# Thirty-two ordered copies into one list: VectorE alone, or VectorE and ScalarE in turn

**Profile.** One profiled execution on the slowest core, in us unless ns is written; L12 is line 12 of the kernel. 1 busy time (PEld: TensorE's weight loads), 2 busy tenths in 40 slices (PEclk: granted clock), 3 DMA queues, 4 the chain that ended last, 5 costly groups with the idle time before them and its releaser, 6 DMA issues.

```text
span 1944.9 us, 32031 instructions
## 1 busy us (share of the span) xinstructions
PE 1321.6 (68%) x8487; PEld 864.1 (44%) x8487; DVE 1463.0 (75%) x3539; ACT 681.5 (35%) x1336; POOL 846.8 (44%) x909
## 2 busy tenths in 40 slices
PE   4799992045556555553687766449998897767777
PEld 3566661034445444452464444345555791111111
DVE  5899995168888888887678888872224627999998
ACT  3666620000000000000567777330000207777676
POOL 0000004277776777750056666400000306887855
PEclk9899995555555555555798889769998797988889
DMA  4899933042121111142113222300000300222211
GB/s 132 281 313 314 328 106 49 9 90 49 50 49 44 49 50 49 50 56 75 50 38 70 48 46 58 111 1 1 1 1 1 104 5 13 42 44 55 44 46 42
DMA packets 123048, 144.03 MB, mean 74 GB/s; under 512 B 20978, under 2 KB 106291, under 8 KB 122553
## 3 DMA queue, kind: packets, MB, share of 16 engines
q1 hardware_dynamic: 97120, 92.56, 15.2%
q0 software_dynamic: 25824, 50.18, 11.7%
HBM read 125.00 MB, written 17.66 MB: 73 GB/s over the span
## 4 chain that ended last, share of the span: by engine, by line
PE 31%; DVE 24%; issue 20%; POOL 8%; DVEq 8%; DMA 6%; ACT 1%; SPq 0%; ACTq 0%; POOLq 0%
PE ps L988 9%; PE ps L580 9%; POOL arena L659 4%; PE ps L1043 4%; PE ps L1155 3%; DVE arena L1790 3%; DVEq L1458 3%; PE ps L1003 3%; DVE arena L1836 3%; DMA arena<-unit_rows,arena 3%; DVE arena L1796 2%; DVE ps L1450 2%; POOL sorted_lists L615 2%; POOL small L722 1%; DVEq L1576 1%
## 5 line engine op out<-in xcount | busy, mean ns | idle before, releaser
L1043 PE MATMUL ps<-ident_bf,arena 128*128 128x128 bf16 x2272 | 267.2, 312 | 246.9 <-DVE small L1450 213.1
L1043 PEld LDWEIGHTS ps<-ident_bf,arena 128*128 128x128 bf16 x2272 | 230.1, 146 | 284.3 <-DVE small L1450 249.9
L638 POOL DMA_INDIRECT arena<-v_table,index_now x320 | 306.3, 957 | 99.2 <-issue 67.4
L1182 PE MATMUL ps<-arena 128*65 128x512 f32 x384 | 208.3, 669 | 45.8 <-DVE arena L1796 45.6
L988 PE MATMUL ps<-arena,adj 128*128 128x385 bf16 x1024 | 212.1, 330 | 9.8 <-DVEq L1239 9.8
L714 POOL DMA_INDIRECT arena<-head_rows,arena x144 | 178.5, 1239 | 63.5 <-issue 35.3
L659 POOL DMA_INDIRECT arena<-unit_rows,arena x144 | 139.2, 967 | 119.2 <-DVE arena L1603 43.0
L1280 DVE MAX8 arena<-ps 128x8 f32<-128x512 f32 x256 | 177.1, 692 | 9.7 <-PE ps L1003 6.9
L1450 DVE CUSTOM_DVE_ANT_0 ps<-arena,ps,small 128x2048 f32<-128x2048 f32 x71 | 167.2, 2355 | 17.1 <-issue 13.2
L1450 DVE CUSTOM_DVE_ANT_0 ps<-arena,ps 128x2048 f32<-128x2048 f32 x71 | 163.1, 2296 | 19.1 <-PE ps L1043 12.6
L580 PE MATMUL ps<-arena,adj 128*128 128x384 bf16 x1024 | 170.3, 328 | 6.8 <-DVEq L1702 6.8
(11 more groups left out here) (271 smaller groups left out, 2364.9 us busy)
## 6 DMA issues: line engine op xcount, KB each, us to landing
arena<-adj_t SPq DMA_DIRECT2D x128, 512.0 KB, 5.3
arena<-v_table,index_now POOLq DMA_INDIRECT x320, 2.5
x_rows<-arena SPq DMA_DIRECT2D x2, 2048.0 KB, 11.5
arena<-unit_rows,arena POOLq DMA_INDIRECT x144, 2.6
arena<-head_rows,arena POOLq DMA_INDIRECT x144, 3.2
head_rows<-arena SPq DMA_DIRECT2D x1, 2112.0 KB, 6.8
unit_rows<-arena SPq DMA_DIRECT2D x1, 2096.0 KB, 6.6
v_table<-arena POOLq DMA_DIRECT2D x32, 64.0 KB, 4.8
```

Source lines behind the costliest of these rows:

```text
L638: pool.indirect_dma_start(gathered[:, s % SLOTS, :], None, table, bass.IndirectOffsetOnAxis(index_now[:, s:s + 1].bitcast(U32), 0)).then_i ...
L1043: ins = nc.tensor.matmul(ps[:, 4 * half + t // 4, (t % 4) * P:(t % 4 + 1) * P], column[:, tt:tt + 1].to_broadcast([P, P]), ident_bf[:], st ...
L1182: ins = nc.tensor.matmul(ps[0:FH + 1, 4 + b * 2 + h, :], cp[:, t, h, :], work3[w][:, h, :], start=(t == 0), stop=(t == T - 1))
```

**Old kernel.**

| what | value |
|---|---|
| median of 3 runs | 1949.18 us (1947.85 to 1949.65) |
| the profiled execution's own time | 1946.48 us |
| its span | 1944.9 us |
| span from 365 to 390 us, in which the copies lie: VectorE busy | 6.08 us of 25.00 |
| the same: ScalarE, GpSimd busy, DMA share | 0.00, 0.00, 0.00 |
| the same: TensorE busy, granted clock | 0.28 us, 0.50 |
| VectorE, TensorE busy over the span | 75%, 68% |

**Computes.**

```python
def _graph_pool(out, adj):
    neg = jnp.finfo(out.dtype).min
    def body(_, adj_blk):
        masked = jnp.where(adj_blk[:, :, None] != 0, out[None, :, :], neg)
        return (None, jnp.max(masked, axis=1))
    _, blocks = jax.lax.scan(body, None, adj.reshape(N // BLOCK, BLOCK, N))
    return blocks.reshape(N, out.shape[-1])

x = x + _graph_pool(jnp.maximum(adj @ (h @ weight) + bias, 0.0), adj)
```

**Patch.** VectorE copies the tiles 0, 2, 4, ... and ScalarE the tiles 1, 3, 5, .... A semaphore `spread` counts the copies, and each copy waits until all before it are counted. Each engine loads its own column numbers. One more step of `listed`, named `spread`, tells ScalarE that `control` and `sorted_rows` are there.

```diff
-LISTED = {... ('member', 'pos', 'lists', 'turns', 'word_id', 'passed', 'flat', 'rows_flip', 'control')}
+LISTED = {... ('member', 'pos', 'lists', 'turns', 'word_id', 'passed', 'spread', 'flat', 'rows_flip', 'control')}
...
+            act.wait_ge(sem("listed"), LISTED["spread"])
+            for i in range(1, T, 2):
+                at = act.value_load(control[0:1, 0, i:i + 1], min_val=0, max_val=(T - 1) * KEEP)
+                act.wait_ge(sem("spread"), i)
+                nc.scalar.activation(flat[:, bass.ds(at, KEEP)], sorted_rows.bitcast(I16)[:, i, 0:KEEP], ACT.Copy
+                                     ).then_inc(sem("spread"), 1)
             act.wait_ge(sem("rows_in"), 32)
...
-            for i in range(T):
+            c.wait(dve)
+            nc.vector.memset(zero_col, 0.0).then_inc(sem("listed"), 1)
+            for i in range(0, T, 2):
                 at = dve.value_load(control[0:1, 0, i:i + 1], min_val=0, max_val=(T - 1) * KEEP)
-                c.wait(dve)
-                c.up(nc.vector.tensor_copy(flat[:, bass.ds(at, KEEP)], sorted_rows.bitcast(I16)[:, i, 0:KEEP]))
-            c.wait(dve)
+                if i:
+                    dve.wait_ge(sem("spread"), i)
+                nc.vector.tensor_copy(flat[:, bass.ds(at, KEEP)], sorted_rows.bitcast(I16)[:, i, 0:KEEP]
+                                      ).then_inc(sem("spread"), 1)
+            dve.wait_ge(sem("spread"), T)
             nc.vector.memset(zero_col, 0.0).then_inc(sem("listed"), 1)
```

More of the change, by code:

```diff
@@ L105, in sb @@
             return ctx.enter_context(nc.sbuf_tensor(name, shape, dt))
-        LISTED = {x: k + 1 for k, x in enumerate(('member', 'pos', 'lists', 'turns', 'word_id', 'passed', 'flat', 'rows_flip', 'control'))}
+        LISTED = {x: k + 1 for k, x in enumerate(('member', 'pos', 'lists', 'turns', 'word_id', 'passed', 'spread', 'flat', 'rows_flip', 'control'))}
         MADE = {x: k + 1 for k, x in enumerate(('ident', 'key_col', 'tri', 'ids', 'turn_of'))}
```

**Outcome.** The kernel needs nearly the same time, 0.37% less.

| | before | after |
|---|---|---|
| median of 20 runs | 1950.36 us | 1947.39 us |
| lowest, highest | 1947.85, 1964.41 us | 1946.11, 1949.97 us |
| ratio after to before, 95% interval | | 0.9963 (0.9947 to 0.9978) |
| profiled execution: its time, its span | 1946.48, 1944.9 us | 1948.65, 1947.0 us |
| granted TensorE clock, mean of the span | 0.774 | 0.778 |

By this ratio the kernel is faster by 0.37%; the two medians alone differ by 0.15%. The reason is that the 20 runs of before stand in two groups: 14 of them at 1947.85 to 1951.91 us (median 1949.5) and 6 at 1961.47 to 1964.41 us (median 1961.8). The 20 of after stand in one group, 2.1 us under the lower and 14.4 us under the upper of these.

A forecast was written before the change was run, and what follows sets the result against it. A serial string on VectorE, no engine's throughput, was taken to bound the copies. Sixteen pairs at 0.90 us, 14.4 us, plus 0.2 against 25.0 save about 10 us, less 1 for collisions: 1940 us, between 1935 and 1947.

The forecast's parts named there:

- A serial string on VectorE bounds the place, and the whole stretch lies on the path: At the 32 copies: VectorE's loads and copies, one every 0.78 us, bound a stretch of about 25 us while GpSimd idles.
- A pair of copies costs 0.90 us, the stretch shrinks by 10 us: VectorE's and ScalarE's copies plus two crossings, 0.90 us; sixteen pairs 14.4 us, memset and wait 0.2, against 25.0 us.
- two crossings of 0.23 us: Between VectorE's and ScalarE's copies: each handover estimated at 0.23 us, from one of 0.43 us that included register arithmetic twice.
- a piece of 0.19 us in the chain of waits: Behind a VectorE copy's start at 370.93: taken as the load of the next column number, from 371.29, lasting 0.19 us.
- VectorE's own cycle of load, arithmetic and check: VectorE's own cycle per copy, 0.78 us, was held to fit inside the pair's 0.90 us.
- The strongest way to the other side: At the copies: full 0.43 us crossings and ScalarE's costly address and load make a pair 1.5 us; no gain, 1949 us.
- All that follows moves forward as a block, and the gain reaches the end nearly whole, less 1 us for small collisions: After the copies: all later work waits for their end, so about 10 us reaches the end, less 1 us.
- a gain of over 0.2%: Whole kernel: faster by over 0.2%, chance 0.76; within 0.2%, chance 0.20; slower by over 0.2%, chance 0.04.

**Why the prediction was half right: the saving was there, and a later collision ate it.**

**The main cause of the measured outcome.** The change saves 12 us in the copies, and most of it is lost some 860 us later. There GpSimd issues 20 indirect stores while VectorE comes to one large two-input addition (128x3968 fp8, 17.9 us) on the diagonal of the adjacency matrix. A store that GpSimd begins while this runs is kept out until it ends: 17.70 us instead of 0.97 in the profiled execution of the changed kernel, and VectorE then idles 14.25 us for a load that waits for the store. That this meeting is the cause was shown by taking it away and by forcing it. With the addition cut into eight, the changed kernel took 1936.0 to 1937.2 us in 4 of 6 runs; with VectorE made to wait for the stores, 1938.3 to 1940.7 us in all 6; unchanged, 1946.1 to 1950.0 us in all 20. Why two of the six runs with the cut took 1946.5 and 1947.6 us is open.

The kernel before suffers the same collision in part of its runs: 6 of its 20 took 1961.5 to 1964.4 us, the others 1947.9 to 1951.9. With the addition cut, all 12 took 1949.0 to 1952.6 us; with the last two stores forced into the addition, all 10 took 1960.5 to 1964.2 us. No run of the unchanged kernel's upper group was profiled, so that these are collisions is concluded from those two. So the measured ratio of 0.9963 mixes two comparisons: 2 us against the runs of before that escape the collision, 14 us against those that do not. With the addition cut in both kernels the difference of medians is 14.1 us (1936.75 against 1950.83), or 14.5 us without the two slow runs of after. With VectorE made to wait for the stores in the changed kernel, it is 11.9 us against the three undisturbed runs of before on the same chip (1938.76 against 1950.62). The saving of 12 us in the copies lies between these.

**A serial string on VectorE bounds the place, and the whole stretch lies on the path: right.** GpSimd waited 29.08 us for VectorE before and 16.97 after.

**A pair of copies costs 0.90 us, the stretch shrinks by 10 us: right in kind, a little too dear.** The prediction added up two copies (0.18 and 0.26 us) and two crossings of 0.23 us from one engine to the other. A pair took 0.76 us, and the stretch shrank by 12.1 us; ScalarE's copy took 0.23 us. From VectorE's copy to ScalarE's the crossing was 0.13 to 0.15 us; on the way back nothing is seen of it, because VectorE's next copy is held by its own load and register work until 0.20 to 0.23 us after ScalarE's has ended. The prediction also took a piece of 0.19 us in the chain of waits for the load itself. It was the register arithmetic behind the load; the load of 0.30 us had begun 0.02 us after the copy's start. VectorE's own cycle of load, arithmetic and check, 0.76 us, is the bound of a pair; the prediction had named this cycle (0.78 us) and held it to fit inside the longer sum. The strongest way to the other side, crossings of 0.43 us on a path of 1.5 us a pair, did not occur.

**All that follows moves forward as a block, and the gain reaches the end nearly whole, less 1 us for small collisions: this step failed.** The later program did not move as a block. In the two profiles, GpSimd's stores had moved forward by 7.6 us (first store at 1214.38 instead of 1221.96), and VectorE's addition by 10.1, so they passed over each other by 2.5 us. In the kernel before the last store had won by 0.07 us. In place of the 1 us taken off for collisions, this one cost 14.4 us (from 10.1 ahead to 4.4 behind), of which 2.3 came back by the end: the profiled span is 2.1 us longer than before. That the lead had shrunk from 12.7 to 10.1 us ahead of the collision should not be read as a loss. The addition begins at 1247.7, 1249.1 and 1252.3 us in three profiles of kernels with the old copies and at 1236.9 to 1237.8 in three with the new, so one profile can be off by several us there.

**Where the 2.5 us come from.** After the change VectorE ran without a stop from the second layer into the addition. Before it, VectorE stood still for 2.57 us there, behind a branch that jumps over code. The change shortens VectorE's program by 79 instructions: 16 copies of five instructions each, less one memset. With 79 instructions put in at a place where VectorE idles, the stop came back (2.36 us), 5 of 12 runs fell to 1936.9 to 1939.4 us, and the other 7 took 1947.7 to 1953.1. So moving code alone took some 9 us off this kernel's time (1938.7 against 1947.4), in a run-to-run lottery. A fetch of code fits, as in all four profiles with such a stop a packet of the queue named instruction starts 0.5 to 0.6 us into it. That it is VectorE's packet is not shown. The Trainium skill ("Runtime: NRT & Kernel Launch", section Instruction fetch mechanics) says that each engine streams its program ahead in blocks and that a taken branch to a target outside the blocks it holds must fetch it first; the stops of 2.57 and 2.36 us and their coming and going with the program's length agree with it.

**What keeps the store out.** The runs show that a store waits out the VectorE operation that it meets, and ends 0.4 to 0.9 us behind it: 17.70, 18.12 and 18.69 us for the whole addition, 2.66 us for a piece of 2.4. The profiles separate the operations by what they read. Of the stores in all profiles, 32 began 0.07 to 0.52 us behind the start of a short VectorE operation with two SBUF inputs, and all took 1.03 to 1.45 us; 25 began 0.05 to 0.58 us behind one that took an input from PSUM, and none took over 0.97 us. The Trainium skill ("SBUF — State Buffer", section SBUF: two separate sides) describes a pair of SBUF ports which VectorE and GpSimd share as "an exclusive lock, not a bandwidth split", held for the whole instruction by whoever starts first. By the same section of the Trainium skill, a VectorE operation with two SBUF inputs takes it only against a GpSimd operation that reads SBUF. The trace agrees: the addition has two SBUF inputs, the stores take their rows and row numbers from SBUF, and the order of start decides. A store 0.07 us ahead of the addition took 0.97 us, one 0.12 us behind it took 18.69. No run here looks at the port itself.

The predicted 1940 us is 7.4 us below the median of 1947.39, which lies just above the top of the range (1947). The forecast of a gain of over 0.2% came true by luck: the 0.37% comes from the 6 runs of before that collided. Against the median of the other 14 the gain is 2.1 us, or 0.11%.

**What to carry to other kernels.**

When an early saving moves one engine against another, look in the rest of the trace for places where a GpSimd-issued DMA stands within a few microseconds of a long VectorE operation with two SBUF inputs: keep such an operation short, by cutting it, or order it behind the stores by a semaphore. If the runs of a kernel fall into two groups at the same clock, profile for one instruction whose duration has jumped, and settle that before changes of half a per cent are judged. And before a chained copy is priced, add up the sequencer's instructions between two copies: they, not the copy, may be the cycle that a second engine halves.

**What was not expected of the hardware.**

- One indirect store issued by GpSimd took 17.70, 18.12 and 18.69 us instead of 0.97, always to 0.9 us behind the end of the 17.9 us operation that it met; with pieces of 2.4 us it took 2.66 and 1.65 us, to 0.4 us behind the piece.
- Less than 0.1 us decides it: stores begun up to 0.02 us behind the start of a VectorE operation with two SBUF inputs were free, those begun 0.07 us behind were kept out. One kernel took 1949 or 1962 us from run to run, most likely because of it.
- An operation of the same size with one input in PSUM held no store (0.97 us, against 1.40 us beside one with both inputs in SBUF).
- Length of program alone, 79 instructions earlier in the stream, made a stop of 2.4 to 2.6 us behind a branch vanish or return.
- A copy at an address loaded at run time cost 0.76 us on VectorE for 0.18 us of copying, the register load being only 0.30 of it.
